# Softmax row sums from the exponentials, a small inversion that is spread by transposes, and layer-norm rows written by GpSimd, in a one-block vision tower

## The edit

Row sums: each exponential also accumulates the sum of its row (`accum_out`) into `prob_sum`, 98 rows by tile and head. VectorE inverts the 98x48 sums of a pair at once; ScalarE copies the inverses 32 times wide (98x1536), TensorE transposes them into PSUM (four transposes for a group, in place of the one product with `sum_rows`), and VectorE multiplies `o` with them as before. Layer norms: `normalised` moves from ScalarE to GpSimd, right behind the factors, for both norms; for the first norm it is one slot earlier. The input `sum_rows` goes; the values keep their rows of ones.

```diff
-LN1_AT, XN_AT, XT_AT = 5, 6, 6
+LN1_AT, XT_AT = 5, 6
...
@@ GpSimd
+            def normalised(which, n, src):
+                pool.wait_ge(norm_ready[which], n + 1)
+                if which:
+                    pool.wait_ge(xt_ready, 2 * min(n + 2, PAIRS))
+                    if n:
+                        pool.wait_ge(combt_ready, n)
+                elif n:
+                    pool.wait_ge(xt_ready, 2 * n)
+                    if n > 1:
+                        pool.wait_ge(x2t_ready, 2 * (n - 1))
+                for t in range(TILES):
+                    last = pool.tensor_scalar(xn[:, t, 0:C], src[:, t, :], rstd[:, which, t:t + 1], neg_mean[:, which, t:t + 1],
+                                              ALU.mult, ALU.add)
+                last.then_inc(xn_written[which], 1)
+                pool.wait_ge(xn_written[which], n + 1)
+                pool.tensor_copy(xn[:, :, C:CD], xn[:, :, CLO:C]).then_inc(xn_ready[which], 1)
...
             norm_factors(0, 0)
+            normalised(0, 0, h[:, 0])
...
                 if 0 <= f < PAIRS and s == X2T_AT:
                     norm_factors(1, f)
+                    normalised(1, f, h[:, f])
                 for tile in gated_due(S):
                     tile_gated(*tile)
                 if q < PAIRS and s == LN1_AT:
                     norm_factors(0, q)
+                    normalised(0, q, h[:, q])
...
@@ ScalarE
-            def normalised(which, n, src):
...
-                for t in range(TILES):
-                    last = nc.scalar.activation(xn[:, t, 0:C], src[:, t, :], ACT.Identity, bias=neg_mean[:, which, t:t + 1],
-                                                scale=rstd[:, which, t:t + 1])
...
                     last = nc.scalar.activation(
                         probs[:, U % PROB_BUFS, e, half, :], scores[0:HALF, half * TOKENS:(half + 1) * TOKENS], ACT.Exp,
-                        bias=neg_max[:, U % PROB_BUFS, e, half:half + 1])
+                        bias=neg_max[:, U % PROB_BUFS, e, half:half + 1],
+                        accum_out=prob_sum[:, pair % 2, 2 * img + half, 2 * hp + e:2 * hp + e + 1])
                 last.then_inc(probs_ready, 1)
+
+            def inv_widened(f):
+                act.wait_ge(inv_ready, f + 1)
+                if f:
+                    act.wait_ge(inv_spread, GROUPS * f)
+                nc.scalar.copy(inv_wide[:], inv_sum[:].unsqueeze(3).to_broadcast([HALF, TILES, HEADS, SLOT])).then_inc(inv_wide_in, 1)
...
                 if 0 <= S - 1 < ALL_UNITS:
                     probst_out(S - 1, 0)
+                if chain and s == INV_AT:
+                    inv_widened(f)
...
-                if chain and s == X2T_AT:
-                    normalised(1, f, h[:, f])
-                if q < PAIRS and s == XN_AT:
-                    normalised(0, q, h[:, q])
...
@@ VectorE
             def o_norm(f, g):
-                dve.wait_ge(sums_ready, GROUPS * f + g + 1)
-                sums, rows = at("sums", f, g)[:, 0:PT], o[:, f % 2, g, :]
-                nc.vector.reciprocal(sums, sums).then_inc(inverse_in, 1)
-                dve.wait_ge(inverse_in, GROUPS * f + g + 1)
-                nc.vector.tensor_tensor(rows, rows, sums, ALU.mult).then_inc(o_normed, 1)
+                dve.wait_ge(inv_spread, GROUPS * f + g + 1)
+                rows = o[:, f % 2, g, :]
+                dve.wait_ge(o_in, OGROUPS * f + GROUPS + g + 1)
+                nc.vector.tensor_tensor(rows, rows, at("inv", f, g)[:, 0:PT], ALU.mult).then_inc(o_normed, 1)
...
+                if chain and s == INV_AT:
+                    dve.wait_ge(probs_ready, 2 * UNITS * (f + 1))
+                    nc.vector.reciprocal(inv_sum[:], prob_sum[:, f % 2]).then_inc(inv_ready, 1)
...
@@ TensorE
-            def sums_spread(f, g):
-                pe.wait_ge(o_in, OGROUPS * f + GROUPS + g + 1)
-                if g == 0:
-                    pe.wait_ge(late_w_in, 16 * len(late_loads))
-                nc.tensor.matmul(taken("sums", f, g)[:, 0:PT], sum_rows[:], o[:, f % 2, g, :], start=True, stop=True).then_inc(sums_ready, 1)
+            def inverse_spread(f, g):
+                pe.wait_ge(inv_wide_in, f + 1)
+                to = taken("inv", f, g)
+                for t in range(TILES):
+                    last = nc.tensor.transpose(to[:, t * HALF:(t + 1) * HALF],
+                                               inv_wide[:, t, 4 * g:4 * g + 4, :].rearrange("q e d -> q (e d)"), ident[0:HALF, 0:HALF])
+                last.then_inc(inv_spread, 1)
```

More of the change, by code:

```diff
@@ L62 @@
 VALUE_LAG = 2
-SUMS_AT, SUMS_LAST_AT, PROJ_AT, X2T_AT, HIDDEN_AT, LOGITS_AT, COMB_AT = 0, 2, 3, 4, 5, 6, 7
+INV_AT, INV_LAST_AT, PROJ_AT, X2T_AT, HIDDEN_AT, LOGITS_AT, COMB_AT = 0, 2, 3, 4, 5, 6, 7
 TILES_AT = {(6, 0): (0,), (6, 1): (1,), (7, 0): (2, 3), (7, 1): (4,), (8, 0): (5,), (9, 0): (6, 7), (10, 0): (8,), (11, 0): (9,),
@@ L183, in ring_uses @@
     if 0 <= f < PAIRS:
-        chain = {(SUMS_AT, 1): [("sums", f, 0), ("sums", f, 1)],
+        chain = {(INV_AT, 1): [("inv", f, 0), ("inv", f, 1)],
                  (PROJ_AT, 0): [("proj", f, 0)], (PROJ_AT, 1): [("proj", f, 1)],
@@ L188, in ring_uses @@
         keys += chain.get((s, part), [])
-        if (s, part) == (SUMS_LAST_AT, 0):
-            last.append(("sums", f, 2))
+        if (s, part) == (INV_LAST_AT, 0):
+            last.append(("inv", f, 2))
     if part:
@@ L281, in vit_kernel @@
         low_rows = sb("low_rows", [128, 2])
-        sum_rows = sb("sum_rows", [128, 128])
         expert_no = sb("expert_no", [HALF, TILES, EXPERTS])
@@ L311, in vit_kernel @@
         neg_max = sb("neg_max", [HALF, PROB_BUFS, 2, 2])
+        prob_sum = sb("prob_sum", [HALF, 2, TILES, HEADS])
+        inv_sum = sb("inv_sum", [HALF, TILES, HEADS])
+        inv_wide = sb("inv_wide", [HALF, TILES, HEADS, SLOT])
         probs_t = sb("probs_t", [HALF, SPREAD_BUFS, 2, 2 * TOKENS])
@@ L374, in vit_kernel @@
         pv_done, o_in = sem("pv_done"), sem("o_in")
-        sums_ready, inverse_in, o_normed = sem("sums_ready"), sem("inverse_in"), sem("o_normed")
+        inv_ready, inv_wide_in, inv_spread, o_normed = sem("inv_ready"), sem("inv_wide_in"), sem("inv_spread"), sem("o_normed")
         proj_ready, h2_ready = sem("proj_ready"), sem("h2_ready")
@@ L406, in vit_kernel @@
         mask_loads = [(masks_raw[half], a["masks"][:, half]) for half in range(2)]
-        late_loads = [(sum_rows[:], a["sum_rows"]), (expert_no[:], a["expert_no"]), (w_proj[:], a["w_proj"]), (b_rt[:], a["b_rt"]), (w_out[:], a["w_out"])]
+        late_loads = [(expert_no[:], a["expert_no"]), (w_proj[:], a["w_proj"]), (b_rt[:], a["b_rt"]), (w_out[:], a["w_out"])]
         def plain(ap):
@@ L431, in emptied @@
                 engine.wait_ge(o_in, n[0] + 1)
-            elif kind == "sums":
+            elif kind == "inv":
                 engine.wait_ge(o_normed, GROUPS * n[0] + n[1] + 1)
@@ L621, in h_raw @@
                                at("tok", q, b)[0:HALF, 0:2 * C].rearrange("q (t c) -> q t c", t=2)).then_inc(h_raw_in, 1)
-            def normalised(which, n, src):
[L625 to L634, removed]
-                for t in range(TILES):
-                    last = nc.scalar.activation(xn[:, t, 0:C], src[:, t, :], ACT.Identity, bias=neg_mean[:, which, t:t + 1],
-                                                scale=rstd[:, which, t:t + 1])
-                last.then_inc(xn_written[which], 1)
-                act.wait_ge(xn_written[which], n + 1)
-                nc.scalar.copy(xn[:, :, C:CD], xn[:, :, CLO:C]).then_inc(xn_ready[which], 1)
             def xt_out(q):
@@ L678, in exponentials @@
             def exponentials(U, e):
+                pair, img, hp = unit(U)
                 scores = at("scores", 2 * U + e)
@@ L729, in _ @@
             nc.scalar.activation(act_warm[:], one[:], ACT.Exp)
-            normalised(0, 0, h[:, 0])
             xt_out(0)
@@ L1040, in _ @@
                     qk_low(pair, g)
-                if chain and s == SUMS_AT + 1:
+                if chain and s == INV_AT + 1:
                     o_norm(f, 0)
@@ L1058, in _ @@
                     row_max(S, 1)
-                if chain and s == SUMS_LAST_AT:
+                if chain and s == INV_LAST_AT:
                     o_norm(f, 2)
@@ L1195, in values @@
                 last.then_inc(pv_done, 1)
-            def sums_spread(f, g):
-                pe.wait_ge(o_in, OGROUPS * f + GROUPS + g + 1)
-                if g == 0:
-                    pe.wait_ge(late_w_in, 16 * len(late_loads))
-                nc.tensor.matmul(taken("sums", f, g)[:, 0:PT], sum_rows[:], o[:, f % 2, g, :], start=True, stop=True).then_inc(sums_ready, 1)
+            def inverse_spread(f, g):
[5 more added lines that the diff above has]
+                last.then_inc(inv_spread, 1)
             def projection(f, b):
                 pe.wait_ge(o_normed, GROUPS * (f + 1))
+                if f == 0 and b == 0:
+                    pe.wait_ge(late_w_in, 16 * len(late_loads))
                 to = taken("proj", f, b)
```

(10 more changed lines are left out.)

## The computation

```python
h = patches(x) @ W.T + b                       # 64 images, 196 tokens, 192 channels
a = layernorm(h)
q, k, v = split(a @ qkv_w.T)                   # 12 heads of 16; q scaled by 16 ** -0.5
attn = q @ k.T + (q @ rpe_w)[bucket]           # relative-position bias by bucket
out = softmax(attn, axis=-1) @ v
h = h + out @ proj_w.T + proj_b
n = layernorm(h)
shared = square(relu(n @ w_fc_sh)) @ w_proj_sh
scores = sigmoid(n @ router_w.T)               # top 2 of 8 experts by scores + balance_bias
w = picked scores / their sum
routed = sum over experts of w * (square(relu(n @ w1[e])) @ w2[e])
h = h + shared + routed                        # all float32
```

## Where the time went without the edit

| what | value |
| --- | --- |
| time, median of 3 | 439.94 us (439.06 to 441.63) |
| the profiled execution: its own time / span of the slowest core | 440.96 us / 439.2 us |
| spans of the 8 cores | 427.6 to 439.2 us |
| TensorE busy (matmuls) | 362.4 us, 83% |
| VectorE busy | 319.5 us, 73% |
| ScalarE busy | 189.0 us, 43% |
| GpSimd busy | 111.3 us, 25% |
| chain that ended last | TensorE 42%, VectorE 42%, ScalarE 7%, issue 4%, GpSimd 1% |

### Profiler output for the unedited kernel

One profiled execution on the slowest core, in us unless ns is written; L12 is line 12 of the kernel. 1 busy time (PEld: TensorE's weight loads), 2 busy tenths in 40 slices (PEclk: granted clock), 3 DMA queues, 4 the chain that ended last, 5 costly groups with the idle time before them and its releaser, 6 DMA issues.

```text
span 439.2 us, 7371 instructions; the slowest of 8 cores (427.6 to 439.2 us)
## 1 busy us (share of the span) xinstructions
PE 362.4 (83%) x2534; PEld 309.7 (71%) x2534; DVE 319.5 (73%) x986; ACT 189.0 (43%) x492; POOL 111.3 (25%) x138
## 2 busy tenths in 40 slices
PE   6678898785787789977997699797997987777797
PEld 4677786664666568856886588686786776677696
DVE  0468999799798957999599669976899945434231
ACT  1044567762436747623366376432465550023000
POOL 1110231210112327430013256400113653014420
PEclk9969898899795879999798699876998699899989
DMA  7991221000000018000000073000000810000810
GB/s 206 244 325 31 56 83 48 10 0 1 1 2 0 2 26 195 1 1 2 0 1 1 1 173 76 2 0 1 0 1 2 206 44 0 0 2 14 204 32 27
DMA packets 13749, 22.24 MB, mean 51 GB/s; under 512 B 2378, under 2 KB 10700, under 8 KB 13456
## 3 DMA queue, kind: packets, MB, share of 16 engines
q1 hardware_dynamic: 13712, 21.77, 18.7%
HBM read 10.93 MB, written 1.20 MB: 28 GB/s over the span
## 4 chain that ended last, share of the span: by engine, by line
PE 42%; DVE 42%; ACT 7%; issue 4%; DMA 2%; POOL 1%; SPq 1%; DVEq 0%; ACTq 0%; POOLq 0%
DVE bank L891 16%; PE bank L1110 11%; PE bank L1268 8%; DVE bank L909 6%; DVE neg_max L901 6%; PE bank L1119 4%; PE bank L1210 4%; PE bank L1175 4%; PE bank L1284 4%; PE bank L1163 2%; PE bank L1191 2%; ACT xn L636 2%; ACT probs L686 2%; DVE stats L826 2%; DVE k L871 1%
## 5 line engine op out<-in xcount | busy, mean ns | idle before, releaser
L891 DVE SCALAR_TENSOR_TENSOR bank<-masks,diff,bank 98x140 f32<-98x140 uint8 (+2 forms) x576 | 150.5, 337 | 10.3 <-PE bank L1163 10.3
L686 ACT ACTIVATE probs<-bank,neg_max 98x196 f32<-98x196 f32 x192 | 71.5, 429 | 74.2 <-DVE neg_max L901 73.9
L1110 PE MATMUL bank<-x2t,w_fc 128*128 128x392 f32 x280 | 69.6, 395 | 9.3 <-DVE xt L842 6.3
L1268 PE MATMUL bank<-w_out,hid 128*98 128x192 f32 x336 | 63.9, 343 | 11.1 <-DVE o L911 6.3
L1268 PEld LDWEIGHTS bank<-w_out,hid 128*98 128x98 f32 x336 | 56.4, 175 | 14.9 <-DVE o L911 7.0
L1110 PEld LDWEIGHTS bank<-x2t,w_fc 128*128 128x128 f32 x280 | 55.8, 216 | 12.3 <-DVE xt L842 6.9
L1175 PE MATMUL bank<-ident,probs 98*98 98x98 f32 x384 | 55.1, 270 | 7.3 <-ACT probs_t L696 7.1
L696 ACT COPY probs_t<-bank 98x392 f32<-98x392 f32 x96 | 47.2, 491 | 28.6 <-PE bank L1175 28.4
L901 DVE TENSOR_REDUCE neg_max<-bank 98x2 f32<-98x392 f32 x96 | 54.4, 566 | 3.3
L574 POOL TENSOR_TENSOR hid<-hid 128x392 f32<-128x392 f32 x42 | 35.1, 838 | 70.0 <-ACT hid L725 69.9
L1175 PEld LDWEIGHTS bank<-ident,probs 98*98 98x98 f32 x384 | 39.8, 137 | 18.2 <-ACT probs_t L696 7.6
(11 more groups left out here) (98 smaller groups left out, 388.7 us busy)
## 6 DMA issues: line engine op xcount, KB each, us to landing
late_gates<-comb_t SPq DMA_DIRECT2D x28, 196.0 KB, 3.3
x<-in_x SPq DMA_DIRECT2D x16, 294.0 KB, 4.4
late_gates<-comb_t SPq DMA_DIRECT2D x24, 98.0 KB, 3.1
hid<-in_w_fc SPq DMA_DIRECT2D x1, 1792.0 KB, 9.9
w_out<-in_w_out SPq DMA_DIRECT2D x1, 1344.0 KB
out<-x SPq DMA_DIRECT2D x8, 147.0 KB
w_tok<-comb_t SPq DMA_DIRECT2D x4, 196.0 KB, 2.8
w_tok<-comb_t SPq DMA_DIRECT2D x8, 98.0 KB, 2.5
```

The lines of the kernel that those rows point to most:

```text
L686: last = nc.scalar.activation(probs[:, U % PROB_BUFS, e, half, :], scores[0:HALF, half * TOKENS:(half + 1) * TOKENS], ACT.Exp, bias=neg_ma ...
L891: nc.vector.scalar_tensor_tensor(out=sc, in0=masks[:, half, m, lo:hi], scalar=diff[:, 2 * img + half, of:of + 1], in1=sc, op0=ALU.mult, op ...
L1110: last = nc.tensor.matmul(out_ap, left[0:rows], right[0:rows], start=i == 0, stop=i == len(terms) - 1)
L1268: last = nc.tensor.matmul(to[0:HALF, second * C:(second + 1) * C], tile[:, t * HALF:(t + 1) * HALF], weights, start=i == 0, stop=i == len( ...
```

## Timing with the edit

Faster: a run takes 8.1% less time than it did.

The kernel after takes 404.14 us (median of 4, 402.52 to 408.54) against 440.37 us (median of 4): a ratio of 0.9193, 95% interval 0.9114 to 0.9273. The profiled execution took 408.54 us, its slowest core spans 406.8 us (395.1 to 406.8 over the cores); the mean granted clock of the cores is 0.917, against 0.897 before.

The account below looks back on a forecast made before the run. VectorE was taken to set the pace between pairs, with TensorE next in line. From 440 us, 19 us came off (13.5 inner stages, 5.5 tail) and 4 us of row sums were added: 425 us, 8 times in 10 between 416 and 437.

Parts of the forecast that it names:

- TensorE is next in line, so of 7.5 us removed for each pair only 4 to 5 come back: Three inner stages between pairs: TensorE limits the return from shorter VectorE reciprocals to 4 to 5 us each, 13.5 us together.
- Each microsecond of VectorE is worth at most one: Unstated in the prediction, which had VectorE lose about 29 us and the kernel gain 19 us from it.
- 5.5 us in the tail: After the last exponentials, the shorter reciprocals were to give back 5.5 us.
- 4 us for the row sums asked of the exponentials: ScalarE: 192 exponentials each cost one more small instruction, 38 us more, mostly in idle time; 4 us exposed.
- The strongest rival in the forecast: About 0.4 us of reads exposed per unit, 19 us, and only 12 us of reciprocals back: 447 us; slower given 0.08.
- A few us more on TensorE for the transposes: Transposing the inverses adds a few us to TensorE, left out of the sum's first order.
- GpSimd writes the norm rows in about the same time, and ScalarE's 44 us of standing were mostly spare: Layer norms: GpSimd takes over 14.9 us of ScalarE's writes in similar time; ScalarE's 44.4 us of waiting was mostly spare.

## Afterwards

### Why the kernel became faster, and by more than twice what was predicted

The cause is the length of the reciprocals on VectorE. Twelve on 128x392 tiles took 2611 ns each, 31.3 us in all; four on 98x48 take 444 ns each, 1.8 us. Two runs show it from both sides: with each of the twelve replaced by a 569 ns copy in the kernel before, and nothing else touched, the time fell from 440.9 to 407.9 us; with the twelve put back into the kernel after, it rose from 404.1 to 441.6 us, the time before (ratio 1.0014, 0.9971 to 1.0057). The change itself brought the kernel from 440.4 to 404.1 us, and its row-sum part alone to 400.5 us. The Trainium skill (VectorE: DVE Perf Modes, section "First, the fixed hardware budget") says that the reciprocal runs as an iterative divide with a repeat count of 8. The trace agrees that it is a long instruction: 2611 ns against 569 ns for a copy of the same tile.

The forecast was faster, 425 us, and the direction and this cause were right; the size was not. In what follows a slot is the time from one attention unit's first row maximum to the next unit's, and the inner stages are the three projection stages between pairs (units 13 to 18, 25 to 30 and 37 to 42). A window row gives the stretch, its length, the busy us of TensorE, its weight loads, VectorE, ScalarE and GpSimd, and the granted clock. The steps of the forecast:

- *TensorE is next in line, so of 7.5 us removed for each pair only 4 to 5 come back.* This is the step that failed, and it hid most of the gain. It was read from busy shares of stretches of 27 to 55 us, and these did not bear it out: in the first such stage TensorE was busy for 18.47 of 27 us, so it had 8.5 us free, and the 25.7 of 30 us of the second include a slot (unit 27 to 28) of 9.68 us at a granted clock of 0.65, which took 6.46 us on a core where the clock was 1.00. In the slot of the first stage that held two reciprocals TensorE was busy for 4.23 us of 10.41; in the third reciprocal's slot it was busy for 8.64 us of 9.64, at a granted clock of 0.83. The three inner stages gave 10.5, 9.8 and 11.6 us, not 4.5 each. The chain of waits would have shown it: from the first reciprocal on, VectorE alone stood in it for 8.4 us (102.6 to 111.0 us on core 5 of the kernel before).

```profile
102.62 2.53 DVE bank L909
...
105.75 2.54 DVE bank L909
...
110.39 0.58 DVE neg_max L901
```

- *Each microsecond of VectorE is worth at most one.* That was the silent assumption, and it failed too. The 24.5 us that the copies took off VectorE were worth 33 us, the 31.3 us put back 37.4. What stands behind the excess is seen in the trace of the kernel before (TensorE by time, core 0): behind the two reciprocals TensorE waited 5.06 us for the exponentials, and then the same work went slower.

```profile
99.32 2.12 PE L1119 MATMUL bank<-w_tok,x 128*98 128x192 f32 x12
...
108.82 0.98 PE L1163 MATMUL bank<-k,queries 32*98 32x196 f32 x8 [5.06 <-ACT probs L686]
109.73 0.89 PE L1175 MATMUL bank<-ident,probs 98*98 98x98 f32 x4
110.42 3.26 PE L1119 MATMUL bank<-w_tok,x 128*98 128x192 f32 x12
113.52 0.82 PE L1202 MATMUL bank<-o,sum_rows 128*128 128x392 f32 x2
```

  VectorE then waited in its turn, 2.26 us, for the last product shown, before the third reciprocal:

```profile
114.38 2.62 DVE L909 RECIPROCAL bank<-bank 128x392 f32<-128x392 f32 x1 [2.26 <-PE bank L1202]
```

  The slot took 9.64 us before and 5.03 after, at granted clocks of 0.83 and 1.00. The price of the clock alone is read between cores that run the same slot of the kernel before, unit 27 to 28, at both levels, core 0 and then core 3:

```profile
204.96:214.63 9.67, 9.67 (x59) 8.45 (x59) 5.83 (x18) 2.77 (x7) 0.00 (x0) 0.65 0.00 0
```

```profile
207.11:213.57 6.46, 6.46 (x59) 5.80 (x59) 5.84 (x19) 2.66 (x7) 0.00 (x0) 1.00 0.00 0
```

  With equal work on VectorE that is 3.2 us for one fall of the clock. Five of eight cores had it there before, all eight with the reciprocals put back, none after the change, and none with the copies in the kernel before. That the clock falls behind TensorE's idle stretches is what the rows show in time order; no run held the clock by itself. The Trainium skill (TensorE: Matmul & The Clock Gate, section "Part 1: The HAM clock gate (the "warmup" mystery)") has TensorE's clock halved when the engine has been idle and full again once it is busy; by that rule a stall on VectorE is paid a second time on TensorE, and the traces agree (on core 5 of the kernel before a granted clock of 0.50, 1.2 GHz, from 110 to 115 us, behind the gap; 1.00, 2.4 GHz, in the slots of the kernel after, where the gap is gone). Other falls stay: unit 17 to 18 has a granted clock of 0.50 before and 0.50 to 0.66 after.
- *5.5 us in the tail.* It was 8.7. There the three reciprocals, 7.8 us, stood in the chain of waits whole (361.4 to 367.8 us with their products, and 373.9 to 376.5).
- *4 us for the row sums asked of the exponentials.* Each is indeed one more instruction, of 207 ns, close to the 198 ns of the row that the forecast took. But it is hidden: with the sums accumulated and unused the kernel before took no longer (ratio 1.000, interval 0.9967 to 1.0033), and with the accumulation taken out the kernel after gained 1.5 us by the medians, which is not clear of the spread. ScalarE had the room: it stood waiting for the maxima for 52 us even after. The strongest rival in the forecast had 0.4 us of reads standing in each of the 48 units, 19 us in all; neither run shows that.
- *A few us more on TensorE for the transposes.* The sign was wrong: 48 of them took 5.4 us where the twelve products with `sum_rows` took 9.3.
- *GpSimd writes the norm rows in about the same time, and ScalarE's 44 us of standing were mostly spare.* Right on both: 502 against 537 ns a row block, and no gain. The part even cost time. Alone in the kernel before it gave 444.2 us (ratio 1.0078, 1.0049 to 1.0107); with it undone in the kernel after, the time is 400.5 us, better than the whole change. With the rows alone in the kernel before, most of this lies in one slot near the end of the first pair, 10 us instead of 7.3, to which TensorE came with a backlog and in which seven of eight cores had a lowered clock; in the kernel after another 2.9 us lie in the tail. The price is shown, the reason for the clock is not.

The sum as it should have stood: 10.5, 9.8 and 11.6 us in the three inner stages (5.3 and 4.6 of the first in the two slots of its reciprocals, by core 0) and 8.7 in the tail, less 3.8 lost near the end of the first pair: 36.8 us by these medians of stretches. The kernel's time fell by 36.2 us, and the span of the median core in the profiled executions by 34.9.

### What to carry to other kernels

Read what a removed instruction is worth from the slot that holds it, not from the shares of a stage: where one engine is busy for 10.3 us of 10.4 and the next for 4.2, all of it comes back. Read a busy share of TensorE together with its granted clock, since at a lowered clock the same work looks like more (9.67 us instead of 6.46). A long instruction on the engine that sets the pace also starves TensorE, and work given to an engine that stands waiting anyway (192 reads of 207 ns on ScalarE) is nearly free. Time the parts of a change one by one; here one of the two cost 0.8% and only the other gained.

### What the runs showed of the hardware

- A reciprocal of a 128x392 float32 tile in PSUM took 2611 ns on VectorE, a copy of the same tile 569 ns.
- Asking an exponential for its row sum adds an instruction of its own, 205 to 207 ns, behind each; two exponentials with their sums take 0.93 us from first start to last end where two without took 0.74.
- A lowered TensorE clock makes one and the same slot 9.67 us instead of 6.46 on neighbouring cores of one run, so times of single slots are to be compared only at equal granted clock.
- GpSimd's two-operation multiply and add with a scalar per row took 502 ns for 98x192, slightly less than ScalarE's 537 ns.
